# Normalised rows turned by VectorE and passed inside SBUF, in an attention and feed-forward kernel on eight cores

### What is the reference?

```python
def _layernorm(x, axis=-1, eps=1e-05):
    m = jnp.mean(x, axis=axis, keepdims=True)
    v = jnp.var(x, axis=axis, keepdims=True)
    return (x - m) / jnp.sqrt(v + eps)

# attention: q = norm(x), k = v = ctx_1024, 16 heads of 32
qp = q @ w_q.T + b_q
kp = k @ w_k.T + b_k
vp = v @ w_v.T + b_v
attn = softmax(einsum('bhtd,bhsd->bhts', qh, kh) * scale)
out = einsum('bhts,bhsd->bhtd', attn, vh) (heads joined) @ out_w.T + out_b
x = x + out
# feed-forward
h = norm(x) @ weight @ aux_weight1 @ aux_weight2
x = x + tanh(h + bias)
```

### What does the change do?

- The eight XT steps are gone. The normalised rows are written in blocks of 32 columns, turned 32 by 32 by VectorE (tx), and passed inside SBUF by four DMAs a tile (passx) to xn_raw. ScalarE and VectorE then make the high and the low part from xn_raw.
- Heads 4 to 7 of tile 0 (T.0.4 to T.0.7) no longer go through TensorE and PSUM, but through tp.0.4 to tp.0.7 on VectorE and pass.0.2 and pass.0.3.
- All orders are new. x0 loads third in place of seventh. The first queries stand ahead of the keys. Some steps change engine: GpSimd had six of the eight second normalisations (ynorm) and now has two, VectorE has the other six.

The orders of ScalarE and VectorE are cut to their first lines here, that of GpSimd is left out.

```diff
@@ -53,8 +53,7 @@
 
 SCORE_BANKS = (0, 1, 2, 3)
 POOL_BANKS = (4, 5, 6, 7)
-K_BANK, KT_BANK, *XT0_BANKS = SCORE_BANKS
-Q0_BANK = XT0_BANKS[1]
+K_BANK, KT_BANK, _, Q0_BANK = SCORE_BANKS
 
 
 
@@ -62,58 +61,58 @@
 
 
 LOADS = """
-w1.0 w0.0 w0.1 w1.1 w0.2 w1.2 x0 w2.2 w2.1 w1.3 w0.3 w2.0 w2.3 wq.3 wk.0 wq.1 wk.3 wq.0 ctx wk.1 wk.2 wq.2 bq x1 wv.2
-wv.1 bk wv.3 x2 wo.2 bf wv.0 bv wo.1 wo.0 x3 wo.3 bo
+w1.0 w0.0 x0 w0.1 w1.1 w1.2 w0.2 w2.1 w2.3 w1.3 w0.3 w2.2 w2.0 wq.3 x1 wq.0 wq.1 ctx wq.2 wk.0 wv.1 wk.1 wk.3 wk.2 bq
+x2 bk wv.0 wv.2 wo.2 x3 wo.0 bv wv.3 wo.1 wo.3 bf bo
 """
 ORDER = {
     "tensor": """
-        WH.0.0 W.0.0 WH.0.1 W.0.1 WH.0.2 HOLD.0.1 HOLD.0.2 HOLD.0.0 W.0.2 XT.0.0 XT.0.1 WH.0.3 W.0.3 W.1.0 W.1.1 W.1.2
-        K.0.0 K.0.1 Q.0.0 K.0.2 K.0.3 Q.0.1 KT.0.0 Q.0.2 S.0.0 Q.0.3 XT.1.0 XT.1.1 W.1.3 Q.1.0 Q.1.1 S.0.1 V.0.0 Q.1.2
-        XT.2.0 Q.1.3 XT.2.1 S.1.0 T.0.0 T.0.1 Q.2.0 T.0.2 T.0.3 T.0.4 T.0.5 T.0.6 Q.2.1 T.0.7 X.0.0 S.1.1 X.0.1 Q.2.2
-        O.0.0 XT.3.0 Q.2.3 XT.3.1 S.2.0 O.0.1 Q.3.0 Q.3.1 Z.0.0 X.1.0 S.2.1 Q.3.2 F.0.0 Q.3.3 Z.0.1 X.1.1 S.3.0 O.1.0
-        F.0.1 O.1.1 Z.1.0 S.3.1 X.2.0 X.2.1 F.1.0 O.2.0 Z.1.1 O.2.1 T.3.4 T.3.5 T.3.6 F.1.1 T.3.7 X.3.0 X.3.1 Z.2.0
-        O.3.0 O.3.1 Z.2.1 F.2.0 Z.3.0 F.2.1 Z.3.1 F.3.0 F.3.1 F.3.2
+        WH.0.0 W.0.0 HOLD.0.1 HOLD.0.2 HOLD.0.0 WH.0.1 W.0.1 WH.0.2 W.0.2 WH.0.3 W.0.3 W.1.0 W.1.1 W.1.2 Q.0.0 Q.0.1
+        K.0.0 K.0.1 K.0.2 K.0.3 Q.0.2 KT.0.0 Q.0.3 S.0.0 W.1.3 Q.1.0 Q.1.1 T.0.0 S.0.1 Q.1.2 T.0.1 T.0.2 Q.1.3 S.1.0
+        V.0.0 T.0.3 Q.2.0 Q.2.1 S.1.1 X.0.0 X.0.1 Q.2.2 O.0.0 Q.2.3 S.2.0 O.0.1 X.1.0 Q.3.0 Q.3.1 S.2.1 X.1.1 Z.0.0
+        O.1.0 Q.3.2 F.0.0 Z.0.1 Q.3.3 S.3.0 O.1.1 F.0.1 Z.1.0 X.2.0 X.2.1 S.3.1 Z.1.1 F.1.0 O.2.0 T.3.4 O.2.1 F.1.1
+        T.3.5 T.3.6 T.3.7 X.3.0 X.3.1 Z.2.0 O.3.0 Z.2.1 O.3.1 F.2.0 Z.3.0 F.2.1 Z.3.1 F.3.0 F.3.1 F.3.2
     """,
     "scalar": """
...
+        hi.w0.0 hi.w0.1 hi.w1.1 hi.w0.2 hi.w1.2 hi.w2.1 hi.w2.3 hi.w1.3 passx.0.0 hi.w2.2 hi.w2.0 fhi.0.0 fhi.0.1
+        fhi.0.2 fhi.0.3 hi.wq.3 xhi.0.0 hi.wq.0 xhi.0.1 hi.wq.1 fhi.1.0 hi.wq.2 hi.ctx.0 hi.wk.1 hi.wk.0 hi.wv.1
+        hi.wk.3 fhi.1.1 hi.wk.2 qbias.0.0 passx.1.0 hi.wv.0 fhi.1.2 hi.wv.2 qbias.0.1 qbias.0.2 kscale.0.0 xhi.1.0
+        qbias.0.3 xhi.1.1 exp.0.0 exp.0.1 exp.0.2 exp.0.3 hi.wv.3 copy.0.0 qbias.1.0 qbias.1.1 fhi.1.3 exp.0.4 exp.0.5
+        exp.0.6 exp.0.7 copy.0.1 qbias.1.2 xhi.2.0 xhi.2.1 qbias.1.3 exp.1.0 exp.1.1 exp.1.2 exp.1.3 copy.0.3 qbias.2.0
...
     """,
     "vector": """
...
+        lo.w0.0 hi.w1.0 xstat.0.0 lo.w0.1 lo.w1.1 xnorm.0.1 xnorm.0.0 lo.w0.2 tx.0.0 tx.0.1 lo.w2.3 lo.w1.3 hi.w0.3
+        lo.w0.3 lo.w2.1 lo.w2.2 lo.w2.0 flo.0.0 flo.0.1 flo.0.2 flo.0.3 xstat.1.0 xlo.0.0 xlo.0.1 lo.wq.1 lo.wq.2
+        xnorm.1.1 xnorm.1.0 lo.ctx.0 flo.1.0 tx.1.0 tx.1.1 flo.1.1 lo.wk.2 lo.wk.3 xstat.2.0 kbias.0.0 lo.wv.0 flo.1.2
+        lo.wv.1 hi.wo.2 xnorm.2.1 max.0.0 max.0.1 xlo.1.0 xlo.1.1 max.0.2 xnorm.2.0 max.0.3 rec.0.0 rec.0.1 xstat.3.0
+        rec.0.2 tx.2.0 tx.2.1 rec.0.3 max.0.4 max.0.5 hi.wo.0 flo.1.3 rec.0.4 max.0.6 max.0.7 rec.0.5 hi.wo.1 tp.0.4
+        xnorm.3.1 copy.0.2 tp.0.5 rec.0.6 xnorm.3.0 rec.0.7 max.1.0 max.1.1 max.1.2 tp.0.6 tp.0.7 xlo.2.0 xlo.2.1
+        max.1.3 rec.1.0 vals.0.0 tx.3.0 rec.1.1 tp.1.0 tx.3.1 max.1.4 max.1.5 max.1.6 tp.1.1 rec.1.2 rec.1.3 clo.0.0
+        max.1.7 clo.0.1 rec.1.4 tp.1.2 tp.1.3 tp.1.4 rec.1.5 res.0.0 rec.1.6 rec.1.7 tp.1.5 max.2.0 max.2.1 tp.1.6
+        tp.1.7 max.2.2 xlo.3.0 xlo.3.1 max.2.3 rec.2.0 ystat.0.0 res.0.1 rec.2.1 rec.2.2 rec.2.3 ynorm.0.0 clo.1.0
...
     """,
     "sync": """
-        pass.1.0 pass.1.1 pass.1.2 pass.1.3 pass.2.0 pass.2.1 pass.2.2 pass.2.3 pass.3.0 store.0.0 pass.3.1 store.0.1
-        store.1.1 store.1.0 store.2.0 store.2.1 store.3.0 store.3.1 store.3.2
+        passx.2.0 pass.0.2 pass.0.3 passx.3.0 pass.1.0 pass.1.1 pass.1.2 pass.1.3 pass.2.0 pass.2.1 pass.2.2 pass.2.3
+        pass.3.0 pass.3.1 store.0.1 store.0.0 store.1.0 store.1.1 store.2.1 store.2.0 store.3.0 store.3.1 store.3.2
     """,
 }
 
...
@@ -216,8 +213,9 @@
         b_k, b_v, b_o, b_f = (sb(n, [P, D]) for n in ("b_k", "b_v", "b_o", "b_f"))
         b_q = sb("b_q", [P, C])
         x_sb = [sb(f"x_sb{t}", [P, SUB, D]) for t in range(TILES)]
-        xn = sb("xn", [P, SUB, D])
+        xn = sb("xn", [P, BLOCKS, SUB, C, BLOCK])
         work.append(sb("work1", [P, SUB, D]))
+        xn_raw = sb("xn_raw", [P, BLOCKS, SUB, C, BLOCK])
         xn_t = [sb(f"xn_t{h}", [P, C, TOK], F32R) for h in (HI, LO)]
         q = [sb(f"q{i}", [P, C, TOK]) for i in range(2)]
         probs = sb("probs", [P, HALVES, HG * SLOTS * KEYS])
...
@@ -302,10 +301,10 @@
 
         def normalise_x(eng, t, s):
             wait(eng, rstd1_done, 1, t, 0)
-
-            wait(eng, ready["XT"], SUB, t - 1, s)
-            eng.tensor_scalar(xn[:, s], x_sb[t][:, s], mv1[:, s, 0:1], rstd1[:, s:s + 1], ALU.subtract,
-                              ALU.mult).then_inc(xn_done[s], 1)
+            eng.wait_ge(xn_moved, 16 * BLOCKS * t)
+            eng.tensor_scalar(xn[:, :, s].rearrange("p b c k -> p c k b"),
+                              x_sb[t][:, s].rearrange("p (c k b) -> p c k b", c=C, b=BLOCKS), mv1[:, s, 0:1],
+                              rstd1[:, s:s + 1], ALU.subtract, ALU.mult).then_inc(xn_done[s], 1)
 
         def store_done(eng, t, s):
 
@@ -315,7 +314,7 @@
 
 
         def yn(t):
-            return work[t % 2] if t < TILES - 1 else xn
+            return work[t % 2][:] if t < TILES - 1 else xn[:].rearrange("p b s c k -> p (b s c k)").rearrange("p (s d) -> p s d", s=SUB)
 
         def zn_t(half, t, s):
             return zn_t_sb[half][:, s] if t < TILES - 1 else xn_t[half][:, :, s * P:(s + 1) * P]
@@ -333,7 +332,7 @@
             if t < TILES - 1:
                 store_done(eng, t, s)
             else:
-                wait(eng, ready["XT"], SUB, t, s)
+                eng.wait_ge(xn_moved, 16 * BLOCKS * TILES)
             eng.tensor_scalar(yn(t)[:, s], x_sb[t][:, s], mv2[:, s, 0:1], rstd2[:, s:s + 1], ALU.subtract,
                               ALU.mult).then_inc(zn_done[s], 1)
 
@@ -354,6 +353,26 @@
             wait(eng, tanh_done, SUB, t, n)
             y = work[t % 2][:, s, cols]
             eng.tensor_tensor(y, y, x_sb[t][:, s, cols], ALU.add).then_inc(out_done[t % 2][n], 1)
+
+        def xn_t_half(part, s):
+            return xn_t[part][:, :, s * P:(s + 1) * P].rearrange("p c (a i) -> p c a i", a=BLOCKS)
+
+        def xn_raw_half(s):
+            return xn_raw[:, :, s].rearrange("p a c i -> p c a i")
+
+        def xn_t_low(eng, t, s):
+            wait(eng, xn_hi, SUB, t, s)
+            eng.tensor_tensor(xn_t_half(LO, s), xn_raw_half(s), xn_t_half(HI, s).bitcast(F32),
+                              ALU.subtract).then_inc(xn_lo, 1)
+
+        def pass_xn(eng, t):
+
+            wait(eng, xn_turned, SUB, t, SUB - 1)
+            wait(eng, xn_lo, SUB, t - 1, SUB - 1)
+            for at in range(BLOCKS):
+                rows = slice(BLOCK * at, BLOCK * (at + 1))
+                eng.dma_start(xn_raw[:, at].rearrange("p s c i -> p (s c i)"),
+                              xn[rows].rearrange("p b s c k -> p b (s c k)")).then_inc(xn_moved, 16)
 
         def ctx_half(part, half):
 
@@ -432,7 +451,7 @@
                     sp.dma_start(probs_t[half][:, pair, at].rearrange("p h i k -> p (h i k)"),
                                  by_block(u)[rows].rearrange("p b h f -> p b (h f)")).then_inc(moved[u], 16)
 
-            run = {"store": store, "pass": pass_pair}
+            run = {"store": store, "pass": pass_pair, "passx": lambda t, _: pass_xn(sp, t)}
             for name, t, n in steps_of("sync"):
                 run[name](t, n)
             for b in range(2):
@@ -463,7 +482,7 @@
                 by_row = rden[:, n].unsqueeze(1).unsqueeze(3).to_broadcast([P, BLOCKS, SLOTS, BLOCK])
                 nc.gpsimd.tensor_tensor(unit(t, n), unit(t, n), by_row, ALU.mult).then_inc(norm_done, 1)
 
-            run = {"xrstd": rstd_x, "yrstd": rstd_y, "norm": normalise_probs,
+            run = {"xlo": lambda t, s: xn_t_low(pool, t, s), "xrstd": rstd_x, "yrstd": rstd_y, "norm": normalise_probs,
                    "hi": lambda w, k: weight_hi(pool, pool.tensor_copy, w, k), "lo": lambda w, k: weight_lo(pool, w, k),
                    "xnorm": lambda t, s: normalise_x(pool, t, s), "ynorm": lambda t, s: normalise_y(pool, t, s),
                    "bias": lambda t, s: add_bias(pool, t, s), "res2": lambda t, s: result(pool, t, s)}
@@ -502,10 +521,10 @@
                 nc.scalar.copy(ctx_half(HI, half), bank("X", t, half)).then_inc(ctx_hi, 1)
 
             def xn_t_high(t, s):
-                wait(act, ready["XT"], SUB, t, s)
+                act.wait_ge(xn_moved, 16 * BLOCKS * (t + 1))
 
                 wait(act, ready["Q"], C, t - 1, C - 1)
-                nc.scalar.copy(xn_t[HI][:, :, s * P:(s + 1) * P], chunks(bank("XT", t, s))).then_inc(xn_hi, 1)
```

(65 more changed lines are left out.)

### What did one profiled run look like?

The page is one execution under the profiler, slowest core; times in us unless marked ns, Lnnn a source line. Parts: engine busy times, 40 slices in busy tenths (PEclk is TensorE's granted clock), DMA queues, the critical chain, the costliest instruction groups (busy, mean ns, idle before and its releaser), DMA issues.

```text
span 138.7 us, 3076 instructions; the slowest of 8 cores (137.2 to 138.7 us)
## 1 busy us (share of the span) xinstructions
PE 132.1 (95%) x1042; PEld 111.0 (80%) x1042; DVE 108.4 (78%) x224; ACT 89.6 (65%) x341; POOL 90.4 (65%) x84
## 2 busy tenths in 40 slices
PE   6999599999999999999999999999999999999980
PEld 6888377889999899977898798788778876888880
DVE  0461797799699699999999889899889965475762
ACT  3330764972589899998998979895696418012331
POOL 2356303083089895978999999975597799972030
PEclk9999999999999999999999999999999999999997
DMA  4999999999920000000654461787106810040044
GB/s 125 179 310 296 295 316 330 297 315 306 263 83 0 0 0 5 0 0 5 152 111 91 108 137 42 172 202 181 38 0 158 249 47 5 0 151 0 0 151 151
DMA packets 12543, 18.28 MB, mean 132 GB/s; under 512 B 1520, under 2 KB 6896, under 8 KB 12528
## 3 DMA queue, kind: packets, MB, share of 16 engines
q1 hardware_dynamic: 12528, 18.10, 47.4%
HBM read 10.75 MB, written 2.10 MB: 93 GB/s over the span
## 4 chain that ended last, share of the span: by engine, by line
PE 82%; DMA 7%; DVE 5%; SPq 2%; POOL 1%; issue 1%; DVEq 0%; ACT 0%
PE ps L654 59%; DMA x_sb<-in_x 7%; PE ps L761 6%; PE ps L790 6%; PE ps L676 5%; PE ps L772 4%; DVE w_lo L300 2%; PE ps L661 2%; SPq L416 2%; POOL rstd L454 1%; DVE xn L307 1%; DVE st L594 1%; DVE w_lo L542 0%; DVEq L595 0%; DVE work L585 0%
## 5 line engine op out<-in xcount | busy, mean ns | idle before, releaser
L494 ACT ACTIVATE probs<-ps,neg_max 128x128 f32<-128x128 f32 x128 | 45.3, 396 | 7.7 <-DVE neg_max L557 7.6
L464 POOL TENSOR_TENSOR probs<-probs,rden 128x512 f32<-128x512 f32 x32 | 33.9, 1072 | 6.9 <-DVE rden L562 6.9
L494 ACT ACTIVATION_READ_ACCUMULATOR probs<-ps,neg_max 128x1 f32 x128 | 30.0, 234 | 0.0
L557 DVE TENSOR_REDUCE neg_max<-ps 128x4 f32<-128x512 f32 x32 | 21.3, 676 | 3.3 <-PE ps L761 3.2
L654 PE MATMUL ps<-xn_t,wq_hi 128*128 128x256 f32 x128 | 20.7, 286 | 0.0
L654 PEld LDWEIGHTS ps<-xn_t,wq_hi 128*128 128x128 f32 x128 | 17.6, 188 | 1.3 <-issue 0.4
L654 PE MATMUL ps<-wo_hi,ctx_o 128*128 128x512 f32 x64 | 17.5, 397 | 0.0
L621 DVE STREAM_TRANSPOSE probs<-probs 128x512 f32<-128x512 f32 x20 | 13.7, 697 | 0.5 <-POOL probs L464 0.5
L654 PEld LDWEIGHTS ps<-wo_hi,ctx_o 128*128 128x128 f32 x64 | 11.6, 188 | 2.6 <-ACT ctx_o L502 0.2
L295 ACT CAST w_hi<-w_raw 128x512 fp32r<-128x512 f32 x10 | 5.9, 618 | 10.3 <-DMA w_raw<-in_w 7.8
L515 ACT ACTIVATE q<-ps,b_q 128x256 f32<-128x256 f32 x16 | 8.4, 523 | 4.8 <-PE ps L654 4.8
(11 more groups left out here) (107 smaller groups left out, 300.8 us busy)
## 6 DMA issues: line engine op xcount, KB each, us to landing
probs_t<-probs SPq DMA_DIRECT2D x40, 128.0 KB, 2.7
w_raw<-in_w SPq DMA_DIRECT2D x8, 256.0 KB, 9.8
x_sb<-in_x SPq DMA_DIRECT2D x4, 512.0 KB, 13.0
out_y<-work SPq DMA_DIRECT2D x7, 256.0 KB, 2.1
...
```

Of the source, the lines that this page charges most:

```text
L464: nc.gpsimd.tensor_tensor(unit(t, n), unit(t, n), by_row, ALU.mult).then_inc(norm_done, 1)
L494: last = nc.scalar.activation(unit(t, n)[:, :, i], scores, ACT.Exp, bias=neg_max[:, n, i:i + 1], accum_out=den[:, n, i:i + 1])
L557: nc.vector.tensor_reduce(neg_max[:, n], by_slot(ps[:, SCORE_BANKS[n % HG]]), AX.X, ALU.max, negate=True).then_inc(max_done, 1)
```

### How fast was the old version?

| | |
|---|---|
| time, median of 3 runs (lowest to highest) | 140.24 us (139.79 to 140.77) |
| the profiled execution: its time, the span of its slowest core | 140.49 us, 138.7 us |
| spans of the eight cores | 137.2 to 138.7 us |
| TensorE busy | 132.1 us (95%), 1042 matmuls |
| VectorE busy | 108.4 us (78%) |
| ScalarE busy | 89.6 us (65%) |
| GpSimd busy | 90.4 us (65%) |
| TensorE's longest wait | 1.5 us, for a half of xn from VectorE |

### Did it help?

Slower: a run takes 4.9% more time than it did.

The changed kernel took 147.06 us (median of 4 runs, 146.78 to 147.42), the kernel before 140.24 us beside it (median of 3, 139.79 to 140.77). The ratio is 1.0493, with a 95% interval of 1.0451 to 1.0536. In the profiled executions the span of the slowest core went from 138.7 to 145.6 us, and all eight cores are slower (142.1 to 145.6 us, before 137.2 to 138.7).

What follows compares the result with a forecast made beforehand. The prediction took TensorE to bound the kernel from about 17 to 130 us. From 140.2 us it took a 5.0 us gain and added 1.8 us for VectorE and the passes: 137.0 us, range 133.5 to 141.0 us.

Steps and rivals of the forecast that it cites:

- TensorE bounds the kernel, so an instruction taken off it shortens the kernel directly: From about 17 to 130 us TensorE sets the pace at full clock; removed work shortens the kernel directly.
- 5.0 us of transposes and of a wait: Gain: 2.5 us from rows of tiles 1 to 3, 1.8 us from probabilities, 0.7 us counted for tile 0.
- the condition that the other engines still feed TensorE: From about 17 to 130 us, TensorE's savings count only if other engines keep supplying it; no price given.
- VectorE's 9.9 of 10 us: VectorE's busy time in the middle of the kernel, near which some 4 us of the added turns fall.
- The price of the passes, taken as 0.3 us: Passes of tiles 0 and 1 compete with loads, delaying key and value weights; 0.3 us taken.
- the fold's 8 us: TensorE's second product of the fold, some 8 us, was to cover the weights' delay by the passes.
- VectorE's extra work, taken as 1.5 us given back: Eight turns of rows add 5.6 us to VectorE; with slack in its order, about 1.5 us is lost.
- The strongest way to the other side, 142.5 us: Tile 0's pass queues; first queries and key weights come 5 us or more late; VectorE stays behind: about 142.5 us.

### Why was the prediction wrong?

It forecast 137.0 us and named 141.0 as the upper end; the kernel took 147.06 us. By its own sum, a changed kernel whose rows cost neither passes nor VectorE's time would take 140.2 - 5.0 = 135.2 us. With both left out, it took 141.83 us. So of the 10.1 us that are missing, 6.6 are a saving that did not come, and about 4 are the passes; VectorE's share was smaller than forecast.

**"TensorE bounds the kernel, so an instruction taken off it shortens the kernel directly": this step failed.** The prediction summed 5.0 us of transposes and of a wait, and counted all of it. The transposes did go, and the size was right (4.4 us of work). But a busy TensorE was not the only full engine. The prediction did set the condition that the other engines still feed TensorE, and then gave it no price. Between the first and the fourth block of scores of the kernel before, where eight of the twelve removed sets of four transposes stood, ScalarE was busy 24.15 of 25.80 us, VectorE 23.45. When three of four transposes of ten of the twelve sets were left out of the kernel before and nothing was added, about 3 us of TensorE's work, the time went from 140.35 to 139.89 us, ratio 0.9989 (0.9946 to 1.0032), and the stretch from 25.8 to 25.6 us. For 50 to 60 us, the prediction looked at VectorE's 9.9 of 10 us and not at ScalarE's 9.8 beside it.

**The price of the passes, taken as 0.3 us, was 4.35 us, and this is the main cause of the outcome: 4.35 of the 6.8 us by which the kernel became slower.** With the passes left out, and turns and all orders kept, the changed kernel took 142.71 us in place of 147.06; in a kernel with the values earlier the same edit gave 3.9 us. The prediction said that tiles 0 and 1 would compete with the loads, and that the fold's 8 us would cover it. The profile shows that it is not covered, because the wait lies on ScalarE and VectorE first, and reaches TensorE through them. Tile 0's pass on ScalarE's list (start us, us), the high part that waits for it, and VectorE behind it:

```profile
14.44 3.10 ACTq L374 DMA_DIRECT2D xn_raw<-xn  x4
...
24.62 0.62 ACT L527 CAST xn_t<-xn_raw 128x512 fp32r<-128x512 f32 x1 [3.43 <-DMA xn_raw<-xn]
```

```profile
25.27 0.69 DVE L365 TENSOR_TENSOR xn_t<-xn_raw,xn_t 128x512 fp32r<-128x512 f32 x1 [1.63 <-ACT xn_t L527]
...
28.82 2.56 DVE L305 TENSOR_SCALAR xn<-x_sb,mv,rstd 128x512 f32<-128x512 f32 x2
31.16 1.75 DVE L299 TENSOR_TENSOR ctx_t_lo<-ctx_raw,ctx_t_hi 128x512 fp32r<-128x512 f32 x1
...
35.23 1.27 DVE L299 TENSOR_TENSOR wk_lo<-wk_raw,wk_hi 128x512 fp32r<-128x512 f32 x2
```

The last of the four DMAs is issued at 16.7 us and lands 7.9 us later, among loads that keep the DMA engines full; a pass without loads lands in 2.5 us. ScalarE stands still for 3.4 us ahead of the high part, though the next query weight had landed by about 22 us. VectorE then works almost without a pause from 26.3 us, and the low parts of the last key weights come at 36.5 us. TensorE waits 0.9 us for the context's low part and 1.4 us for those weights, and the first scores start at 40.6 to 42.6 us on the eight cores, against 35.3 to 36.8 us before and 36.6 to 39.2 us with the passes left out. So the passes account for about half of the delay of the first scores, 2.9 of 5.7 us as medians of the cores, and cost about 2 us more behind them. The issue by ScalarE is not the point: with the passes of tiles 0 and 1 issued by SyncE, the kernel took 146.68 us.

**VectorE's extra work, taken as 1.5 us given back, was about 0.9 us.** With the turns and the slow writes left out as well, the time fell from 142.71 to 141.83 us, which isn't clear of noise. The work itself was under-counted: beside 5.3 us of turns, writing the rows in blocks of 32 takes 0.88 us a half as a median in place of 0.545 us, 2.7 us for eight halves.

**The new orders had no term at all.** With neither passes nor turns, the kernel still took 141.83 us, 0.8% slower than the kernel before (ratio 1.0082, 1.0032 to 1.0132), with 4.4 us less for TensorE to do. With the rows back on TensorE, in the new orders, it took 149.35 us: in these orders the eight sets and what hangs on them cost 7.5 us, so that what a set is worth is a matter of the order, too. In the changed kernel most of TensorE's gain went in one hole: after tile 0's second block of scores it waits 2.5 us for the last low part of the fold, and what follows runs at half clock. Windows of the changed kernel (start and end, length, then busy us of TensorE, its weight loads, VectorE, ScalarE and GpSimd, granted clock, DMA share, GB/s):

```profile
47.90:53.60 5.70, 2.03 (x38) 1.45 (x37) 5.59 (x14) 5.70 (x27) 5.60 (x6) 0.95 0.15 31
53.60:56.40 2.80, 2.75 (x13) 2.75 (x14) 2.79 (x7) 2.80 (x19) 2.80 (x4) 0.50 0.53 124
56.40:59.70 3.30, 3.30 (x17) 3.30 (x17) 1.85 (x5) 2.07 (x10) 1.46 (x1) 0.50 0.00 0
```

TensorE worked 2.0 of 5.7 us, then had a granted clock of 0.50, which is the lower level, 1.2 GHz, for 6 us. At that level a chunk of queries takes 2.73 us (53.65 to 56.38) instead of 1.41. The Trainium skill, "TensorE: Matmul & The Clock Gate", section "What's actually happening", has just these two levels, half clock after idleness. In the hole VectorE, ScalarE and GpSimd are all busy 5.59 us or more of 5.7.

The clock and the wait can be told apart, as all eight cores wait there, yet one of them, core 2, keeps the full clock. From tile 0's second block of scores to tile 1's first, core 2 and then the slowest core:

```profile
49.64:57.46 7.82, 5.14 (x64) 4.78 (x65) 7.79 (x17) 7.82 (x38) 7.76 (x7) 1.00 0.31 67
```

```profile
49.97:60.40 10.43, 7.92 (x65) 7.60 (x65) 8.97 (x20) 8.50 (x39) 8.46 (x8) 0.67 0.23 50
```

At full clock the stretch takes 7.82 us, with ScalarE busy for all of it, which is just what it took before the change with 7.4 us of work for TensorE in place of 4.7. Leaving TensorE's work out won nothing here. The lower clock then adds 1.3 us on three cores and 2.4 to 2.6 us on four, and core 2 has the shortest span of the eight, 142.1 us. Taking the fold earlier moved the wait to the exponentials (146.91 us), and giving TensorE other work there moved the hole to the next block (148.23 us).

**The strongest way to the other side, 142.5 us, was the right mechanism, sized too small**: the passes among full DMA engines delay queries and keys, and TensorE doesn't catch up. It stopped at "5 us or more" for the start, which is what was seen (5.7 us later scores), but left out that TensorE's 4.4 us wouldn't be redeemed and that holes bring a lower clock.

Not settled: which of the many moved steps makes the 0.8% that remain with neither passes nor turns, and whether orders exist in which the passes pay. The traces say where it lies: with neither passes nor turns the first scores start at 37.1 us as a median of the cores, 1.6 us later than before, and the rest takes as long as before (97.9 against 98.0 us). That ScalarE sets the length is seen in one block's stretch, where it is busy for all of 7.82 us, and argued for the others; no run made ScalarE's work shorter.
